# Attention and feed-forward block in fp32: a new order of every engine's program, and ten more identity matmuls

### What is the reference?

```python
x = x + attention(layernorm(x), ctx)     # q, k, v, softmax over 77 keys, 16 heads of 32
x = x + ffn(layernorm(x))                # (x U1) V1 + b1 -> gelu -> (. U2) V2 + b2, rank 128, hidden 2048

def attention(xn, xf):                   # xf: (77, 384), layer-normed too
    q = (xn @ Wq + bq).reshape(B, T, H, hd)
    k = (xfn @ Wk + bk).reshape(B, N, H, hd)
    v = (xfn @ Wv + bv).reshape(B, N, H, hd)
    w = softmax(einsum('bthd,bnhd->bhtn', q, k) / sqrt(hd))
    return einsum('bhtn,bnhd->bthd', w, v).reshape(B, T, D)
```

### What was edited?

Every helper stays what it computes. The calls of all four engines are put in a new order; for that, `max_pass` and `reduce_max` are cut in two calls each, `normalise` in one call per tile, `down2` in a high and a low part, and the second-half `split` in `split_hi` and `split`. The identity matmuls go from 9 to 13 ahead of the context's transposes and from 2 to 8 behind them, and `keys(0)` and `keys(1)` now stand ahead of `turn(0)`. In the second half of the attention, `scores(0, 0)` and `scores(0, 1)` move behind some or all of the `max_pass(1, ...)`, and `weights_values(0, 0)` to `(0, 3)` are divided by `turn_max(1)` and `scores(1, 0)`. The diff below leaves out helpers that are only given a name.

```diff
         @block.tensor
         def _(pe):
             def warm_up(n):
+                pe.wait_ge(ident_done, 1)
                 for _ in range(n):
                     pe.matmul(key_bank[:, 0:P], ident[:], ident[:], start=True, stop=True)
+
+            def turn_context():
+                pe.wait_ge(ctx_norm, 1)
+                for c in range(LC):
+                    mm = pe.transpose(ctx_bank[:, N * c:N * (c + 1)], c_nrm[:, P * c:P * (c + 1)], ident[0:N, 0:N])
+                mm.then_inc(ct_full, 1)
 
             def turn(t):
                 half, i = divmod(t, 2)
...
                 if half == 1 and g == 1:
                     pe.wait_ge(v_done, 1)
                 if n >= 2:
-                    pe.wait_ge(q_lo, n - 1)
+                    pe.wait_ge(q_lo, G if n == G else n - 1)
                 for i, c in enumerate((0, 2, 1, 3)):
                     if g == 0:
                         pe.wait_ge(xt_dve if c >= 2 else xt_act, 2 * half + i // 2 + 1)
...
                                    start=(i == 0), stop=(i == DC - 1))
                 mm.then_inc(q_full, 1)
 
-            def max_pass(half, g):
-                n = G * half + g
-                pe.wait_ge(q_hi, n + 1)
-                if n == 0:
+            def max_pass(half, g, k):
+                t, s = 2 * half + k, 2 * g + k
+                pe.wait_ge(q_hi, G * half + g + 1)
+                if half == 0 and s == 0:
                     pe.wait_ge(kbd_dve, 2)
                     pe.wait_ge(kbd_act, 2)
-                if half == 1 and g == 0:
+                if half == 1 and s == 0:
                     pe.wait_ge(u1_done, 1)
-                for k in range(2):
-                    t, s = 2 * half + k, 2 * g + k
-                    deep = 4 if half == 0 else 2
-                    if s >= deep:
-                        pe.wait_ge(max_done, 2 * G * half + s + 1 - deep)
-                    pe.matmul(max_bank[half][s % 4][:, 0:J * N], qh[:, g, tile_cols(t)], kbd[:, g, :],
-                              start=True, stop=True).then_inc(max_full, 1)
+                deep = 4 if half == 0 else 2
+                if s >= deep:
+                    pe.wait_ge(max_done, 2 * G * half + s + 1 - deep)
+                pe.matmul(max_bank[half][s % 4][:, 0:J * N], qh[:, g, tile_cols(t)], kbd[:, g, :],
+                          start=True, stop=True).then_inc(max_full, 1)
 
             def turn_max(half):
                 pe.wait_ge(max_done, 2 * G * (half + 1))
...
                     mm = pe.matmul(o, v1s[:, 0, cols], mid[:, 1, half_cols(half)], start=False, stop=True)
                 mm.then_inc(h_full, 1)
 
-            def down2(half, pair):
+            def down2_hi(half, pair):
                 n = FP * half + pair
                 if half == 0:
                     pe.wait_ge(h_hi_act, pair + 1)
...
                     for part in range(2):
                         pe.matmul(o, u2s[:, part, f, :], hs[:, n % HOLD, 0, TH * i:TH * (i + 1)],
                                   start=(f == 0 and part == 0), stop=False)
+
+            def down2_lo(half, pair):
+                n = FP * half + pair
+                o = u2_bank[half][:, 0:TH]
                 pe.wait_ge(h_lo, n + 1)
                 for i in range(2):
                     f = 2 * pair + i
...
                     pe.wait_ge(mid2_done, 2)
                 pe.matmul(out_bank[t][:], mid2[:, tile_cols(t)], v2[:], start=True, stop=True).then_inc(out_full, 1)
 
-            pe.wait_ge(ident_done, 1)
-            warm_up(9)
-            pe.wait_ge(ctx_norm, 1)
-            for c in range(LC):
-                mm = pe.transpose(ctx_bank[:, N * c:N * (c + 1)], c_nrm[:, P * c:P * (c + 1)], ident[0:N, 0:N])
-            mm.then_inc(ct_full, 1)
-            warm_up(2)
+            warm_up(13)
+            turn_context()
+            warm_up(8)
+            keys(0)
+            keys(1)
             turn(0)
-            keys(0)
             turn(1)
-            keys(1)
             keys(2)
             project_q(0, 0)
             project_q(0, 1)
-            max_pass(0, 0)
             project_q(0, 2)
-            max_pass(0, 1)
+            max_pass(0, 0, 0)
+            max_pass(0, 0, 1)
+            max_pass(0, 1, 0)
             project_q(0, 3)
-            max_pass(0, 2)
+            max_pass(0, 1, 1)
+            max_pass(0, 2, 0)
+            max_pass(0, 2, 1)
             turn(2)
             turn(3)
-            max_pass(0, 3)
             values(0)
             values(1)
+            max_pass(0, 3, 0)
+            max_pass(0, 3, 1)
+            values(2)
+            project_q(1, 0)
+            mean_u1()
             turn_max(0)
-            values(2)
-            mean_u1()
+            project_q(1, 1)
+            max_pass(1, 0, 0)
+            max_pass(1, 0, 1)
+            project_q(1, 2)
+            max_pass(1, 1, 0)
             scores(0, 0)
-            project_q(1, 0)
-            project_q(1, 1)
-            max_pass(1, 0)
+            max_pass(1, 1, 1)
+            max_pass(1, 2, 0)
+            project_q(1, 3)
+            max_pass(1, 2, 1)
+            max_pass(1, 3, 0)
+            max_pass(1, 3, 1)
             scores(0, 1)
-            project_q(1, 2)
-            max_pass(1, 1)
-            project_q(1, 3)
-            max_pass(1, 2)
-            max_pass(1, 3)
-            for g in range(G):
-                weights_values(0, g)
             turn_max(1)
+            weights_values(0, 0)
+            weights_values(0, 1)
             scores(1, 0)
+            weights_values(0, 2)
+            weights_values(0, 3)
+            scores(1, 1)
             turn_y(0)
-            scores(1, 1)
+            weights_values(1, 0)
+            weights_values(1, 1)
             turn_back(0)
             turn_back(1)
-            down1(0)
-            weights_values(1, 0)
-            spread_rstd(0)
-            weights_values(1, 1)
             weights_values(1, 2)
             weights_values(1, 3)
-            for pair in range(RING):
-                hidden(0, pair)
+            down1(0)
+            spread_rstd(0)
             turn_y(1)
-            for pair in range(FP):
-                down2(0, pair)
-                if pair + RING < FP:
-                    hidden(0, pair + RING)
-                if pair == 2:
-                    turn_back(2)
-                if pair == 3:
-                    turn_back(3)
-                if pair == 4:
-                    down1(1)
-                    spread_rstd(1)
-                if pair + RING >= FP:
-                    hidden(1, pair + RING - FP)
-            for pair in range(FP):
-                down2(1, pair)
-                if pair == 1:
-                    up2(0)
-                    up2(1)
-                if pair + RING < FP:
-                    hidden(1, pair + RING)
+            hidden(0, 0)
+            hidden(0, 1)
+            hidden(0, 2)
+            hidden(0, 3)
+            turn_back(2)
+            hidden(0, 4)
+            turn_back(3)
+            down2_hi(0, 0)
+            down2_lo(0, 0)
+            hidden(0, 5)
+            down2_hi(0, 1)
+            down2_lo(0, 1)
+            down1(1)
+            spread_rstd(1)
+            down2_hi(0, 2)
+            down2_lo(0, 2)
+            hidden(0, 6)
+            down2_hi(0, 3)
+            hidden(0, 7)
+            down2_lo(0, 3)
+            down2_hi(0, 4)
+            down2_lo(0, 4)
+            down2_hi(0, 5)
+            down2_lo(0, 5)
+            hidden(1, 0)
+            hidden(1, 1)
+            down2_hi(0, 6)
+            hidden(1, 2)
+            down2_lo(0, 6)
+            hidden(1, 3)
+            down2_hi(0, 7)
+            down2_lo(0, 7)
+            hidden(1, 4)
+            hidden(1, 5)
+            down2_hi(1, 0)
+            down2_lo(1, 0)
+            down2_hi(1, 1)
+            down2_lo(1, 1)
+            hidden(1, 6)
+            down2_hi(1, 2)
+            hidden(1, 7)
+            down2_lo(1, 2)
+            down2_hi(1, 3)
+            down2_lo(1, 3)
+            down2_hi(1, 4)
+            down2_lo(1, 4)
+            up2(0)
+            down2_hi(1, 5)
+            down2_lo(1, 5)
+            down2_hi(1, 6)
+            down2_lo(1, 6)
+            down2_hi(1, 7)
+            down2_lo(1, 7)
+            up2(1)
             up2(2)
             up2(3)
 
...
-            act.wait_ge(consts, 1)
-            act.activation(table[:], mhalf[:, 0:1], ACT.Exp)
-            act.wait_ge(vec_in, DMA)
-            act.wait_ge(ct_full, 1)
-            for c in range(LC):
-                act.activation(c_t[:, c, :], ctx_bank[:, N * c:N * (c + 1)], ACT.Identity, bias=col["tb"][:, c:c + 1],
-                               scale=col["tg"][:, c:c + 1]).then_inc(ct_done, 1)
+            context()
             turned(0)
-            act.wait_ge(kh_done, 1)
-            act.wait_ge(zeroed, 1)
-            for j in range(2, J):
-                act.activation(kbd[HD * j:HD * (j + 1), :, N * j:N * (j + 1)], kh[HD * j:HD * (j + 1), :, :],
```

(382 more changed lines are left out.)

27 lines of the change are left out of this document (4 added, 23 removed).

### What does the profiler show before the change?

How to read it: one execution, slowest core, us unless ns; L and a number is a source line. 1 busy time by engine, 2 the same in 40 slices (tenths; PEclk the granted TensorE clock), 3 DMA queues, 4 the chain that set the end, 5 groups by cost and what they waited for, 6 DMA issues and landing times.

```text
span 107.4 us, 2059 instructions; the slowest of 8 cores (103.4 to 107.4 us)
## 1 busy us (share of the span) xinstructions
PE 90.5 (84%) x673; PEld 73.3 (68%) x673; DVE 54.7 (51%) x119; ACT 45.5 (42%) x87; POOL 23.0 (21%) x34
## 2 busy tenths in 40 slices
PE   2928999989939998399799659998889799999770
PEld 2919998869328885255288455698889699699520
DVE  0285036798591245700207901729960669787650
ACT  5003113313606594201215793488747685355100
POOL 6225003020540080800000028900076000000000
PEclk9999999999999999955555999999999999999998
DMA  2988999997000000000000000000000000041005
GB/s 38 223 224 271 328 314 178 341 326 297 21 0 0 0 6 0 3 0 0 0 6 0 0 0 0 6 0 0 0 6 0 6 0 0 0 158 37 6 0 195
DMA packets 3354, 8.03 MB, mean 75 GB/s; under 512 B 502, under 2 KB 579, under 8 KB 3088
## 3 DMA queue, kind: packets, MB, share of 16 engines
q1 hardware_dynamic: 3344, 7.90, 24.3%
HBM read 6.85 MB, written 1.05 MB: 74 GB/s over the span
## 4 chain that ended last, share of the span: by engine, by line
PE 67%; DVE 12%; issue 9%; DMA 4%; ACT 3%; POOL 1%; DVEq 1%; ACTq 0%; SPq 0%; POOLq 0%
PE bank L239 11%; PE bank L208 5%; DMA xs<-in_x 4%; PE bank L304 3%; PE bank L364 3%; PE bank L310 3%; PE bank L368 3%; PE quad L383 3%; PE bank L365 3%; PE quad L399 3%; PE quad L282 2%; PE quad L304 2%; PE bank L341 2%; PE quad L341 2%; PE quad L310 2%
## 5 line engine op out<-in xcount | busy, mean ns | idle before, releaser
L528 ACT ACTIVATE wv<-bank,vec 128x256 f32<-128x256 f32 x32 | 13.4, 469 | 6.8 <-PE bank L368 6.2
L239 PE MATMUL bank<-xt,wq 128*128 128x256 f32 x64 | 15.9, 398 | 0.4 <-DVE ql L621 0.4
L239 PEld LDWEIGHTS bank<-xt,wq 128*128 128x128 f32 x64 | 12.4, 200 | 2.6 <-issue 1.0
L690 DVE TENSOR_TENSOR hs<-wv,hs 128x512 fp32r<-128x512 f32 x16 | 10.9, 687 | 5.2 <-ACT hs L535 4.3
L493 ACT ACTIVATE w<-quad 77x1024 f32<-77x1024 f32 x8 | 7.7, 1014 | 10.1 <-PE quad L291 10.1
L364 PE MATMUL bank<-mid,v1s 128*128 128x256 f32 x32 | 9.6, 300 | 0.6 <-DVE mid L677 0.6
L368 PE MATMUL bank<-mid,v1s 128*128 128x256 f32 x32 | 9.1, 284 | 0.0
L365 PE MATMUL bank<-mid,v1s 128*128 128x256 f32 x32 | 9.0, 282 | 0.0
L835 POOL TENSOR_TENSOR v1s<-v,v1s 128x512 fp32r<-128x512 f32 x4 | 5.0, 1269 | 12.7 <-ACT v1s L514 12.7
L621 DVE SCALAR_TENSOR_TENSOR ql<-bank,vec,qh 128x256 fp32r<-128x256 f32 x8 | 3.8, 480 | 7.6 <-ACT qh L488 7.6
L488 ACT ACTIVATE qh<-bank,vec 128x256 fp32r<-128x256 f32 x8 | 3.8, 474 | 8.2 <-PE bank L239 8.2
(11 more groups left out here) (142 smaller groups left out, 177.8 us busy)
## 6 DMA issues: line engine op xcount, KB each, us to landing
xs<-in_x SPq DMA_DIRECT2D x4, 256.0 KB, 6.0
wq<-in_Wq SPq DMA_DIRECT2D x4, 256.0 KB, 7.6
v<-in_V SPq DMA_DIRECT2D x1, 1024.0 KB, 14.1
u<-in_U SPq DMA_DIRECT2D x1, 1024.0 KB, 15.9
out<-xs SPq DMA_DIRECT2D x4, 256.0 KB, 2.0
wk<-in_Wk SPq DMA_DIRECT2D x3, 256.0 KB, 5.6
wv<-in_Wv SPq DMA_DIRECT2D x1, 768.0 KB, 10.7
u<-in_U SPq DMA_DIRECT2D x1, 256.0 KB, 11.7
```

The lines of the kernel that those rows point to most:

```text
L239: mm = pe.matmul(o[:, 0:TH], wq[:, g, P * c:P * (c + 1)], xt[:, c, half_cols(half)], start=(i == 0), stop=(i == DC - 1))
L528: act.activation(h[:, n % 2, TH * i:TH * (i + 1)], h_bank[n % RING][:, TH * i:TH * (i + 1)], ACT.Gelu_apprx_tanh, bias=col["b1"][:, f:f + ...
L690: dve.tensor_tensor(hs[:, n % HOLD, 1, :], h[:, n % 2, :], hs[:, n % HOLD, 0, :], ALU.subtract).then_inc(h_lo, 1)
```

### How fast was the old version?

| | us |
|---|---|
| time, median of 2 runs | 112.06 (109.53 and 114.60) |
| time of the profiled execution | 109.06 |
| its span on the slowest core (core 7) | 107.4 |
| spans of the 8 cores | 103.4 to 107.4 |
| PE busy | 90.5 (84%) |
| DVE busy | 54.7 (51%) |
| ACT busy | 45.5 (42%) |
| POOL busy | 23.0 (21%) |

### Faster or slower?

The edit saved 15.1% of the run time.

The changed kernel takes 92.84 us (median) against 109.34 us before: a ratio of 0.849, 95% interval 0.846 to 0.852. The forecast was 104.9 us, 101.5 to 109.3. The profiled execution took 92.94 us, with a span of 91.3 us on core 1, the slowest. Some executions of a kernel are slower, with a lower clock on one or both dies; medians here are over all executions, ratios and their intervals compare the fast ones alone.

What follows compares the result with a forecast made beforehand. TensorE (PE), busy 90.5 of 107.4 us, was taken to set the time; -4 (clock) - 3 (idle time) + 2.8 (identity matmuls) = -4.2 us on 109.06 gave 104.9 us, range 101.5 to 109.3.

Steps and rivals of the forecast that it cites:

- the gaps: TensorE idle time around U1's mean, the transposed second norm and 40 to 45 us: 3 of 5.3 us saved.
- the cost of the identity matmuls: Ahead of keys and queries: four extra matmuls free, six behind the context's transposes at 0.46 us each add 2.8 us.
- the later fall of the clock: Half speed after 45 us on core 7: kept-back first-half scores remove or shorten it, saving 4 of 7 us.
- falls elsewhere: Other gaps may lower the clock elsewhere; in the worst case, about 112 us; slower by over 2% had chance 0.09.

### Why was the prediction wrong: the identity matmuls, counted as a cost, made a gain, and the order was worth nearly three times what was counted?

The changed kernel takes 92.84 us against 109.34 before; 104.9 was forecast. The direction was right, and the fall of the clock and the gaps were the right places to look. Of the three terms, the cost of the identity matmuls had the wrong sign, the gaps were taken at about a third of what the order brought, and only the later fall of the clock had a fair size.

**The main cause.** The gain of 16.5 us has two parts of nearly the same size. One is TensorE's rate: the old order, with nothing changed but 10 more identity matmuls ahead of the keys and 27 that nobody reads in the places where TensorE waited, took 0.931 of the time before (0.918 to 0.943), which is 7.6 us of 109.3. The other is the order of the useful work: from there to the changed kernel the spans fall from 100.1 to 91.3 us on a core that shows a clock of 1.000 in both. By edits the split is another one, as the new order does both: it closes the gaps and by that keeps the clock up. With the new order and the old 9 and 2 identity matmuls the kernel took 95.37 us, so the order brings about 14 us in all and the ten identity matmuls 2.5 us.

**The cost of the identity matmuls.** The forecast priced one at 0.46 us, from the first ones of the kernel before, and six of them on the path at 2.8 us. This is the step that failed outright: it took the rate of TensorE at the start as given. On core 7 of the kernel before, the slowest, all the work up to 16 us ran at half rate, 1.2 GHz, and the granted-clock column, which read 1.00 there, did not show it. The durations did: 16 instructions of the keys took 3.53 us, and 1.98 us after the change. The eight behind the context's transposes take 1.99 us together, not 3.7, and the queries start 2.7 us earlier on the slowest core instead of 2.8 us later. The counts alone show it too: put into the old order, 13 and 8 moved the start of the queries from 16.36 to 14.07 us; taken out of the new order, they cost 2.5 us (95.37 us). Before, the 18 instructions of the nine identity matmuls were followed by 2.2 us of idle time and then by slow work; with 26, TensorE was at full rate at about 8 us even where a wait of 1.4 us came between. That is not safe on every core: in the old order with 26, one core of eight was back at half rate behind a wait of 1.85 us (16 identity instructions in 3.56 us), and another run had a core at full rate behind one of 2.25 us. The Trainium skill, "TensorE: Matmul & The Clock Gate", section "What's actually happening", says that the throttled state is the default and that activity releases it; the traces agree, with 0.23 us for an early identity instruction and 0.12 us for a later one.

**The later fall of the clock.** The forecast saw that the fall to 0.50 at 45 us came behind a stretch in which TensorE was busy for 3.26 of 5 us, and that the scores kept back would fill it. It then counted 4 of the 7 us, for fear of falls elsewhere. There are none: all cores show 0.995 to 1.000. That the gaps are needed for the falls is shown by filling them with useless matmuls: 105.47 us, 0.964 of the time before, and a clock of 1.00 from 20 to 100 us on all cores. That a gap is always followed by a fall is not so. Core 0 of the kernel before has the same gaps between 40 and 45 us, and no fall behind them; its falls come at 30 to 35 and 55 to 60 us (0.66 and 0.75). Its rows give the stretch, its length, the busy time of PE, PEld, DVE, ACT and POOL with instructions, the granted clock and DMA:

```profile
40.00:45.00 5.00, 2.92 (x16) 1.95 (x18) 3.38 (x8) 1.68 (x4) 2.19 (x3) 1.00 0.00 2
45.00:50.00 5.00, 4.22 (x75) 2.78 (x78) 0.76 (x2) 1.20 (x2) 0.34 (x1) 1.00 0.00 0
```

Another run shows the reverse: with the feed-forward layer in the old order on three engines, TensorE stood idle for 6.0 us around 60 us on the slowest core, and the next stretch of 5 us had a granted clock of 0.50. The late falls alone came out at 3.6% of the whole kernel, about 4 us (2.5 to 5.3), so the 4 us counted was a fair size for that part, though the reason given for it, falls elsewhere, did not come; the early part was what was missed.

**The gaps.** The idle time of TensorE was counted at 3 us of 5.3, on the ground that VectorE has the same work and new waits come up. Measured at equal clock, the order is worth 8.8 us. Of these, 4.8 us lie ahead of the scores of the second half, about as much as the 4.9 us of useless matmuls that fit in there; 1.0 us between these and the first hidden product; and 2.9 us in the feed-forward layer, which the forecast left out although the diff rewrites it. With the feed-forward layer back in the old order, two cores at full clock had spans 4.0 to 4.8 us longer; why that is more than 2.9 us is open. As read from the two programs, the gaps close because work without a pending input stands in them: `weights_values(0, 2)` and `(0, 3)` behind the first scores of the second half (`turn_max(1)` stands ahead of all four groups), `weights_values(1, ...)` around the transposes of x1. How much each single move brings was not measured.

**The sum.** In place of -4 for the later falls, -3 for the gaps and +2.8 for the identity matmuls, the runs give about -4 for the later falls, -8.8 for the order, and for the early rate the -3.6 us that are left of the 7.6 (2.5 us where it was measured by itself, in the new order).

### What carries over to other kernels?

Before a matmul is priced, compare its time per instruction with that of the same work late in the kernel: a start at half rate shows there even where the granted clock reads 1.00, and cheap matmuls in idle time can then shorten the path. A gap on TensorE costs its own length and, where a stretch at half rate follows, up to half of that stretch more; so filling gaps with useful work can pay twice, and the two parts can be told apart by filling the gaps with useless work first. The programs of all engines form one schedule: an old order on three engines beside a new one on the fourth cost 10 us, some 5 of them by a single wait and the slow stretch behind it (100.4 us on two cores with the wait, 95.3 and 95.5 us without).

### What did the runs show of the hardware that was not expected?

- On core 7 of the kernel before the granted clock read 1.00 from 0 to 20 us, while matmuls ran at half the rate of later ones (16 instructions of the keys 3.53 us against 1.98 in the changed kernel). On core 2 of the same execution, with the same 3.53 us, it read 0.74. So a mean near 1.00 does not say that the start was fast.
- Cores with the same program differ in when their clock falls: in the kernel before, cores 4 and 7 fell to about 0.50 at 45 us, cores 0 and 1 at 30 and 55 us; with 13 and 8 identity matmuls in the old order, one core had 0.996 and a span of 100.0 us, another 0.915 and 106.1 us. The time is that of the worst of the eight, so gaps cost more than a mean core shows.
- The 27 useless matmuls wrote 32 of the 128 partitions of a PSUM bank whose other partitions hold scores that ScalarE reads, and the spans show no cost of it: 100.1 us with them, 100.0 us without them on a core at full clock.
